# Softmax sums from a column of ones in two self attentions of an eight-core decoder kernel

**Trace summary.** How to read it: one execution, slowest core, us unless ns; L and a number is a source line. 1 busy time by engine, 2 the same in 40 slices (tenths; PEclk the granted TensorE clock), 3 DMA queues, 4 the chain that set the end, 5 groups by cost and what they waited for, 6 DMA issues and landing times.

```text
span 270.0 us, 5564 instructions; the slowest of 8 cores (265.5 to 270.0 us)
## 1 busy us (share of the span) xinstructions
PE 237.9 (88%) x1944; PEld 192.7 (71%) x1944; DVE 174.7 (65%) x440; ACT 159.0 (59%) x444; POOL 29.8 (11%) x70
## 2 busy tenths in 40 slices
PE   1997999999999999974896998899987899899896
PEld 1665678859999999752674776788875656568774
DVE  2555499755889988677757995332555565788620
ACT  2293278735677778557942996434392284379732
POOL 0002200023001000012112451100100100100010
PEclk9999899979999999997759799799999999999999
DMA  6999999989399999999200000000000000000000
GB/s 136 258 218 288 298 265 294 297 271 282 117 281 320 268 298 332 285 329 331 74 0 2 4 2 0 0 0 2 1 2 1 0 2 0 0 2 2 5 0 17
DMA packets 23035, 35.70 MB, mean 132 GB/s; under 512 B 1960, under 2 KB 19568, under 8 KB 22384
## 3 DMA queue, kind: packets, MB, share of 16 engines
q1 hardware_dynamic: 22464, 34.82, 43.8%
q10 hardware_dynamic: 544, 0.52, 0.9%
HBM read 35.23 MB, written 0.11 MB: 131 GB/s over the span
## 4 chain that ended last, share of the span: by engine, by line
PE 53%; issue 19%; DVE 15%; ACT 9%; POOL 4%; POOLq 0%; DVEq 0%; ACTq 0%
PE ring L680 7%; PE attn_out L877 6%; PE ring L866 5%; PE attn_out L824 4%; ACT P L1005 4%; PE turned L766 4%; PE ring L739 3%; PE turned L656 3%; PE ring L857 3%; PE attn_out L841 3%; PE attn_out L802 3%; DVE P_turned L1360 2%; DVE negm L1333 2%; ACT P L1015 2%; DVE keys_self L1279 2%
## 5 line engine op out<-in xcount | busy, mean ns | idle before, releaser
L1005 ACT ACTIVATE P<-ring,negm 112x112 f32<-112x112 f32 (+1 forms) x80 | 34.8, 449 | 21.0 <-DVE negm L1333 20.4
L766 PEld LDWEIGHTS turned<-ident,P 112*125 112x125 f32 (+1 forms) x208 | 29.3, 177 | 13.9 <-DVE P_turned L1360 5.0
L766 PE MATMUL turned<-ident,P 112*125 112x112 f32 (+1 forms) x208 | 35.5, 286 | 2.5 <-DVE P_turned L1360 1.6
L1333 DVE TENSOR_REDUCE negm<-ring 112x1 f32<-112x375 f32 (+1 forms) x44 | 24.3, 560 | 8.7 <-PE ring L747 5.8
L1360 DVE TENSOR_TENSOR P_turned<-turned,P_turned 125x336 f16<-125x336 f32 (+1 forms) x44 | 23.4, 531 | 4.8 <-ACT P_turned L1026 4.3
L1111 POOL TENSOR_TENSOR nrm<-mv,neghalf 112x1 f32<-112x1 f32 x11 | 6.4, 579 | 170.6 <-DVE mv L1186 170.6
L1005 ACT ACTIVATE P<-ring,negm,dmul 112x112 f32<-112x112 f32 (+1 forms) x32 | 17.7, 563 | 7.0 <-POOL negm L1119 7.0
L1026 ACT ACTIVATE P_turned<-turned 125x336 f16<-125x336 f32 (+1 forms) x44 | 20.8, 476 | 1.3 <-PE turned L766 1.2
L739 PE MATMUL ring<-keys_context_plain,keys_self 128*112 128x375 f16 x96 | 20.0, 328 | 0.3 <-DVE keys_self L1279 0.2
L656 PE MATMUL turned<-causal,ident 112*112 112x448 bf16 x69 | 18.4, 390 | 0.0
L802 PEld LDWEIGHTS attn_out<-values_context,P_turned 125*128 125x128 f16 (+1 forms) x336 | 15.5, 98 | 1.8 <-DVE P_turned L1360 1.0
(11 more groups left out here) (209 smaller groups left out, 544.1 us busy)
## 6 DMA issues: line engine op xcount, KB each, us to landing
late_w<-in_L_xattn_e_w_dram SPq DMA_DIRECT2D x12, 1024.0 KB, 13.3
ff_w<-in_L_xattn_e_w_dram SPq DMA_DIRECT2D x2, 1024.0 KB, 16.2
attn_w<-in_L_xattn_e_w_dram SPq DMA_DIRECT2D x2, 1024.0 KB, 12.1
late_w<-in_L_xattn_wkv_dram SPq DMA_DIRECT2D x1, 2048.0 KB, 13.7
ff_w<-in_L_xattn_ff_w_dram SPq DMA_DIRECT2D x1, 2048.0 KB, 14.5
rows<-in_rows_dram SPq DMA_DIRECT2D x1, 1680.0 KB, 16.5
ff_w<-in_L_xattn_ff_w_dram SPq DMA_DIRECT2D x1, 1024.0 KB, 17.2
attn_w<-in_L_xattn_wq_dram SPq DMA_DIRECT2D x1, 1024.0 KB, 15.4
```

Of the source, the lines that this page charges most:

```text
L766: last = pe.transpose(TP[j % 2][0:w, i * T:(i + 1) * T], P[0:T, j % NP, i * w:(i + 1) * w], ident[0:T, 0:T])
L1005: last = act.activation(P[0:T, j % NP, cs], frm[0:T, cs], ACT.Exp, bias=negm[:, j % 4, i:i + 1], scale=scale, accum_out=sums[:, parity(L), ...
L1333: dve.tensor_reduce(negm[:, j % 4, 0:L.per], src, AX.X, ALU.max, negate=True).then_inc(s["max_done"], 1)
```

**Old kernel.**

- time, median of 3 runs: 271.25 us (270.5 to 271.25)
- the profiled execution's own time: 271.81 us
- span of the profiled core (slowest of 8): 270.0 us (265.5 to 270.0 us)
- PE busy: 237.9 us (88%)
- DVE busy: 174.7 us (65%)
- ACT busy: 159.0 us (59%)
- POOL busy: 29.8 us (11%)
- chain that ended last: PE 53%, issue 19%, DVE 15%, ACT 9%, POOL 4%

**Task.**

```python
def _attn(q_in, k_in, v_in, wq, bq, wk, bk, wv, bv, wo, bo, causal):
    ...
    scores = jnp.einsum('bqhd,bkhd->bhqk', Q, Kp) / jnp.sqrt(jnp.float32(HD))
    if causal:
        mask = jnp.tril(jnp.ones((Sq, Sk), bool))
        scores = jnp.where(mask, scores, -jnp.inf)
    a = jax.nn.softmax(scores, axis=-1)
    o = jnp.einsum('bhqk,bkhd->bqhd', a, V).reshape(Bq, Sq, Dm)
    return o @ wo + bo
```

**Patch.** The values of a plain self attention are stored 17 columns a head: 16 values and a one (a zero in the low half). For the first eight heads the values' product is 17 columns wide, so its last column is the sum of the probabilities, and the exponentials of these heads have no `accum_out`. GpSimd fills the columns in a new step `ones`, which stands behind `xb` in the list; the first values' product waits for it. The inverse of the first half reads the product's column, behind the second values' product. All four score products and their maxima are moved ahead of the values' projection and of the first turn, and the two `beat` steps of the order go.

```diff
-    "plain": "k0 q0 k1 s0 mx0 q1 s1 mx1 ex0 ex1 v s2 mx2 ve tp0 s3 mx3 rs0 te0 ex2 | tp1 beat4 av0 te1 ex3 | beat2 tp2 av1 fin0 te2 rs1 |"
+    "plain": "k0 q0 k1 s0 mx0 q1 s1 mx1 ex0 ex1 s2 mx2 s3 mx3 tp0 te0 v ex2 ve | tp1 av0 te1 ex3 | tp2 av1 rs0 fin0 te2 rs1 |"
              " tp3 bits tro0 av2 te3 | seed av3 wh |",
...
     out += [("trx", L, 0)] + list(between) + [("trx", L, 1), ("xb", L)]
...
+    if L.kind == "attn" and not L.cross and not L.quant:
+        out.append(("ones", L))
     out += list(after)
...
+def summed_by_one(L, half):
+
+    return half == 0 and L.kind == "attn" and not L.cross and not L.quant
...
+        vH = vS[:, :, 0:H * ONE].rearrange("p a (h d) -> p a h d", h=H)
...
                                 wait_emptied(pe, ("v", L.name))
+                                pe.wait_ge(s["ones_made"], 2 * plan.ones["ones", L.name] + 2)
...
+                            wide = ONE if summed_by_one(L, half) else L.hd
...
-                                    last = pe.matmul(O[half][:, ho * L.hd:(ho + 1) * L.hd], p, v, start=c == 0 and ti == 0,
+                                        v = vC[:, c, lv, vs] if L.cross else vS[:, lv, vs] if L.wide else vH[:, lv, h, 0:wide]
+                                    last = pe.matmul(O[half][:, ho * wide:(ho + 1) * wide], p, v, start=c == 0 and ti == 0,
...
-                                                  accum_out=sums[:, parity(L), h:h + 1])
+                            add = {} if summed_by_one(L, h // (H // 2)) else {"accum_out": sums[:, parity(L), h:h + 1]}
+                            last = act.activation(P[0:T, j % NP, cs], frm[0:T, cs], ACT.Exp, bias=negm[:, j % 4, i:i + 1], scale=scale, **add)
...
+                    elif kind == "ones":
+
+                        if L is not L0SA:
+                            pool.wait_ge(s["xn_done"], plan.normed["ln", L.name] + 1)
+                        pool.memset(vH[:, 0, :, HD], 1.0).then_inc(s["ones_made"], 1)
+                        pool.memset(vH[:, 1, :, HD], 0.0).then_inc(s["ones_made"], 1)
...
+                        if summed_by_one(L, half):
+                            dve.wait_ge(s["av_done"], plan.slot[last_slot] + 1)
+                            of = O[half][0:T, 0:H // 2 * ONE].rearrange("p (h d) -> p h d", d=ONE)[:, :, HD]
+                        else:
+                            wait_emptied(dve, last_slot)
+                            of = sums[:, parity(L), hs]
+                        dve.reciprocal(rout[:, hs], of).then_inc(s["inverse_done"], 1)
```

More of the change, by code:

```diff
@@ L40 @@
 SLOTS = 4
+ONE = HD + 1
 HOME = [0, 1, 2, 3, "ff", "attn", 0, 1]
@@ L321, in __init__ @@
         self.tp_act = self.order(lambda k, L: k == "te" and not L.quant)
+        self.ones = self.order(lambda k, L: k == "ones")
         self.fin = self.order(lambda k, L: k == "fin")
@@ L482, in network @@
             "scaled_act", "tp_done", "tp_hi", "turned", "av_done",
-            "inverse_done", "fin_done", "y_full", "y_free", "hid_split", "w2_high", "w2_split", "w1_high", "w1_split", "input_high", "input_split", "b1_high", "b1_split", "gate_full", "rt_max", "rt_exp", "rt_gap", "rt_w", "comb_done", "stored"]}
+            "ones_made", "inverse_done", "fin_done", "y_full", "y_free", "hid_split", "w2_high", "w2_split", "w1_high", "w1_split", "input_high", "input_split", "b1_high", "b1_split", "gate_full", "rt_max", "rt_exp", "rt_gap", "rt_w", "comb_done", "stored"]}
         ring_free = [sem(f"ring_free{i}") for i in range(NRING)]
@@ L800, in _ @@
                                     else:
-                                        v = vC[:, c, lv, vs] if L.cross else vS[:, lv, vs]
-                                    last = pe.matmul(O[half][:, ho * L.hd:(ho + 1) * L.hd], p, v, start=c == 0 and ti == 0,
+                                        v = vC[:, c, lv, vs] if L.cross else vS[:, lv, vs] if L.wide else vH[:, lv, h, 0:wide]
+                                    last = pe.matmul(O[half][:, ho * wide:(ho + 1) * wide], p, v, start=c == 0 and ti == 0,
                                                      stop=c == L.chunks - 1 and ti == len(terms) - 1)
@@ L967, in _ @@
                         wait_full(act, ("v", L.name))
-                        act.activation(vS[:, 0, 0:D], ring_bank(("v", L.name))[0:T, 0:D], ACT.Copy).then_inc(s["part_done"], 1)
+                        act.activation(vH[:, 0, :, 0:HD], ring_bank(("v", L.name))[0:T, 0:D].rearrange("p (h d) -> p h d", h=H), ACT.Copy
+                                       ).then_inc(s["part_done"], 1)
                     elif kind == "kce":
@@ L1004, in _ @@
                             scale = dmul[0:T, 2 * (L.quant - 1):2 * L.quant - 1] if L.quant else 1.0
-                            last = act.activation(P[0:T, j % NP, cs], frm[0:T, cs], ACT.Exp, bias=negm[:, j % 4, i:i + 1], scale=scale,
-                                                  accum_out=sums[:, parity(L), h:h + 1])
+                            add = {} if summed_by_one(L, h // (H // 2)) else {"accum_out": sums[:, parity(L), h:h + 1]}
+                            last = act.activation(P[0:T, j % NP, cs], frm[0:T, cs], ACT.Exp, bias=negm[:, j % 4, i:i + 1], scale=scale, **add)
                         last.then_inc(ring_mark(("s", L.name, n)), 1)
@@ L1305, in _ @@
                         if kind == "ve":
-                            hi, lo, src = vS[:, 0, 0:D], vS[:, 1, 0:D], b[0:T, 0:D]
+                            hi, lo, src = vH[:, 0, :, 0:HD], vH[:, 1, :, 0:HD], b[0:T, 0:D].rearrange("p (h d) -> p h d", h=H)
                         elif kind == "vce":
@@ L1370, in _ @@
                         hs = slice(half * H // 2, (half + 1) * H // 2)
-                        wait_emptied(dve, ("s", L.name, (half + 1) * (L.slots // L.halves) - 1))
-                        dve.reciprocal(rout[:, hs], sums[:, parity(L), hs]).then_inc(s["inverse_done"], 1)
+                        last_slot = ("s", L.name, (half + 1) * (L.slots // L.halves) - 1)
+                        if summed_by_one(L, half):
[5 more added lines that the diff above has]
+                        dve.reciprocal(rout[:, hs], of).then_inc(s["inverse_done"], 1)
                     elif kind == "fin":
@@ L1387, in _ @@
                             dve.wait_ge(s["av_done"], last_slot + 1)
+                            wide = ONE if summed_by_one(L, half) else L.hd
                             ins = dve.tensor_tensor(Osb[:, half, 0:w].rearrange("p (h d) -> p h d", h=nh),
-                                                    src.rearrange("p (h d) -> p h d", h=nh),
+                                                    O[half][0:T, 0:nh * wide].rearrange("p (h d) -> p h d", h=nh)[:, :, 0:L.hd],
                                                     rout[:, hs].unsqueeze(2).to_broadcast([T, nh, L.hd]), ALU.mult)
```

**Estimate beforehand.** Before the first values' product, ScalarE's exponentials and TensorE's score products were taken to bound the two plain self attentions. The sum was 271.25 + 5.6 + 1.0 = 277.9 us, less 0.4 us: 277.5 us, between 274.5 and 279.5 us.

**After the run.** Change in run time: +3.0%.

The changed kernel takes 280.12 us (median of 4 runs, 278.6 to 280.48) against 271.25 us before. By these medians that is 8.9 us slower, and 0.6 us above the range that was given. The recorded ratio is 1.0298, with a 95% interval of 1.0242 to 1.0353. All times from here on are medians of fast runs, since in some runs of a kernel the cores of one die show a lower granted clock and take longer.

A forecast was written before the change was run, and what follows sets the result against it.

The forecast's parts named there:

- The delay of the product: First self attention: the first values' product waits for GpSimd's fills behind the residual row sum, 24.2 us instead of 18.14 us.
- The two fills: First self attention: GpSimd's small fills follow the residual sum ending at 23.66 us, putting the first values' product at 24.2 us.
- 0.5 us was to be regained: First self attention, product to next normalization's statistics, 7.9 us: perhaps 0.5 us regained because the seed no longer waits.
- The half clock behind the idle time: TensorE after 6 us without work may run as slowly as at the kernel's start: 1 us added.
- less 0.4 us for what the two layers save: Two plain self attentions: their savings together take 0.4 us off the sum of 277.9 us.
- 0.3 us either way: Last self attention: ScalarE waits for the second and third score tiles; expected effect 0.3 us in either direction.
- The ScalarE time: Plain self attentions: accumulator reads of eight heads go, 0.09 us each, saving about 0.7 us of ScalarE a layer.
- The second score tile: Last self attention: ScalarE waits for the second and third score tiles, their TensorE order being unchanged; 0.3 us either way.
- The rival: Later stages absorb the delay as streaming weights land early; ScalarE's 0.7 us a layer shows, 270.0 us; faster given 0.05.

**Why the prediction had the direction and the cause, and was short by 2.6 us.**

The prediction was 277.5 us with a range of 274.5 to 279.5 us; the kernel took 280.12 us, against 271.25 us before.

The main cause of the loss is the one that was forecast: in the first self attention the first values' product waits for GpSimd's two fills of the column of ones, and GpSimd, in program order, fills behind the residual row sum and so behind the landing of the bias rows. On the slowest core the rows' sum began at 21.98 us, the fills ended at 23.67 us and the product ran at 23.77 us; over the eight cores its median start went from 17.3 to 23.9 us. With nothing but the fills moved ahead of GpSimd's wait for the rows, the kernel took 272.6 us, 3.2 us above the kernel before on its chip, where the change is 8.9 us above it on its own: the place of the fills is worth about 5.7 us of the 8.9, from two times that lie 3.2 us apart. The same wait, put alone into the kernel before, made it 5.8 us slower (275.21 against 269.4 us).

Term by term:

- The delay of the product was put at 24.2 - 18.1 = 6.1 us. It measured 6.6 us by the medians, of which 0.8 us is a later landing of the rows in the profiled execution; it was 5.6 us in a second profile of the same file, and 5.6 us from the slowest core before to the slowest after (18.14 to 23.77 us). The two fills, estimated at about 0.5 us, took 0.2 us from the start of the first to the end of the second.
- Of the 7.9 us from the product to the statistics of the next normalization, 0.5 us was to be regained, because the seed (the residual rows that ScalarE copies into the output projection's bank) is ready by then. At full clock (28 products without a use in the wait) this way took 7.7 us against 8.0 us before: 0.3 us regained.
- The half clock behind the idle time was put at 1 us, from the first products of the kernel, and this is the term that was mis-sized on the core that sets the time. Keeping the clock at 1.00 through the wait cut this way from 9.2 to 7.7 us by the medians: 1.5 us. On the slowest core the way took 10.78 us, 2.85 us more than on the slowest core before, where 0.5 us more was forecast from both terms. Its granted clock was 0.50 from 24 to 27 us and 0.65 from 27 to 31 us, and fell once more, to 0.54 from 33 to 36 us; the other seven cores took 9.05 to 9.45 us.
- That the next stage gives time back was not in the sum. The cross attention took 30.0 us in place of 31.2 us. In the kernel before, the granted clock was 0.76 from 24 to 27 us and 0.75 from 27 to 31 us on core 0, at the end of the first self attention, where TensorE had waited for the seed, and its next stage took 31.3 us; on core 3, where it stayed at 1.00, 29.8 us. In the changed kernel it is back at 1.00 before that stage begins on seven cores; on the eighth, the slowest, the stage took 31.1 us. The loss moved to the other side of the boundary.
- The step that failed is "less 0.4 us for what the two layers save", with "0.3 us either way" for the last self attention. That stage took 19.0 us in place of 17.8 us, 1.2 us more on the median core and 1.5 us more from one slowest core to the other. The ScalarE time did go, 0.09 us a head, but the first attention could not show it, since its product hangs on the rows, and in the last one ScalarE waited for the second maximum (0.29 us) and the first turn of the probabilities (0.53 us) instead. The second score tile, which the prediction named, is the first of these waits; for the third, which the new order moves forward, no wait shows. In the last self attention the first product waits for the values' copy, which the new order puts behind the third tile's exponentials. This product came 0.28 us later, the last one 0.17 us later or more, and the clock fell to half near the end, which added 0.6 to 0.9 us to the last part. With the fills first and the old order the kernel took 271.0 us, level with the 270.7 us of the kernel before on that chip: the rest of the loss came with the new order, and not with the column of ones. With the new order and the same warming products the fills first gave 273.39 us, 4.0 us above the kernel before on its chip.
- The time is that of the slowest core, and it lay 4.2 us above the median core, where it was 3.0 us before. The prediction had no term for that. From the slowest core before to the slowest after, the product's delay (5.6 us), the way behind it (2.85 us), the 1.3 us given back by the cross attention and the first part of the expert stage, and the last self attention (1.5 us) add up to the 8.7 us between their spans. So the terms that were too small were partly paid for by one that was left out, and the nearness of 277.5 us owes something to that.

The rival, that streaming weights absorb the delay and the time is 270.0 us, did not occur: the expert stage took as long as before in both its parts (24.8 and 29.9 us on most cores), and only the 1.2 us of the cross attention came back.

What stays open is why the clock falls in the last self attention. It fell on two of eight cores in the kernel before and on all eight in the changed one. The six warming products, back in their old places in the new order, did not hold it on six of eight cores (273.39 us, no faster than the same kernel without them), and in the old order with the column of ones it fell on four of eight. It is open as well where all of the new order's cost lies: in the last self attention the order alone made 0.5 us at full clock, and 0.9 us by the medians (18.9 against 18.0 us), out of more than 3 us of kernel time.

**What to carry to other kernels.**

A helper engine that runs in program order hands on every wait that stands ahead of its work: before a new dependence is put on it, look in the trace for what its next instruction waits for, here 21.5 us for a transfer that the new fills did not need. Fills of constants belong ahead of an engine's first wait. Where a stage ends on a transfer, shorter work inside it shows only as idle time, and idle time of TensorE can be paid for a second time, with the clock of what follows: here 1.5 us by the medians behind a wait of about 6 us, and nearly twice that on the slowest core.

**What the runs showed of the hardware that was not expected.**

- TensorE's clock fell to the lower level behind 5.85 us of idle time, and 28 products without a use, 5.50 us of them, held it at the upper level; the same four products took 2.85 us and 1.51 us.
- In the last self attention of the changed kernel the clock also fell in a stretch without a long wait: on core 1 TensorE was busy for 2.62 of 3.00 us at a granted clock of 1.00, then for 1.19 of 2.50 us with a wait of 1.46 us in it at 0.94, and from 231.5 to 236.5 us the granted clock was 0.50.
- A read of the accumulator costs ScalarE little: four exponentials took 1.09 us without reads, and 1.45 us from the start of the first to the end of the last read with them, 0.09 us a head.
- At the start of the kernel before, on core 5, the records give a granted clock of 1.00 from 6 to 10 us, while twelve projection products took 2.88 us there and 1.56 us later. The granted clock on record is the same in both places and the durations are not, so for the first microseconds of this kernel the duration of equal products is the better guide.
